# Attention over edges: one-hots computed by ScalarE, and a weighting that reads the probabilities from PSUM

### What is the reference?

```python
q, k, v = [(x @ w).reshape(n, H, D) for w in (Wq, Wk, Wv)]
scores = jnp.einsum('ehd,ehd->eh', q[row], k[col]) / math.sqrt(D)
smax = jax.ops.segment_max(scores, col, num_segments=n)
exp = jnp.exp(scores - smax[col])
ssum = jax.ops.segment_sum(exp, col, num_segments=n)
alpha = exp / (ssum[col] + 1e-08)
out = jax.ops.segment_sum(v[row] * alpha[..., None], col, num_segments=n)
```

### Which lines change?

The one-hot is no longer one comparison on VectorE. ScalarE computes for each tile the distance |column - rel| and then, for the group of four, max(0, 1 - distance), into the same buffer; for this it has a new buffer for the distances and a constant 1. It does so at the end of each of its steps, two groups ahead, before the exponential where there is one. VectorE's weighting takes its second operand, the probabilities, from the PSUM tile `ps_b` in place of the copy in `rhs`; the copy is still made, since the sums need it, and the weighting still waits for it. TensorE overwrites `ps_b` only after the weighting of the half before.

```diff
@@ -1057,8 +1057,10 @@
         keys = sb("e_keys", [P, 2, HALF, C])
+        apart = sb("e_apart", [P, 2, QT, P])
         hot = sb("e_hot", [P, 2, HALF, P])
         hot_t = sb("e_hot_t", [P, 2, QT, P])
+        one = sb("e_one", [P, 1])
...
+        apart_ok = sem("e_apart_ok")
@@ -1189,6 +1192,21 @@
 
         @block.scalar
         def _(act):
+            def one_hot(i, u):
+
+                j, h, q = i * U + u, u // 4, u % 4
+                if not early(i, u, 2):
+                    act.wait_ge(hot_ok, j - 1)
+                for k in range(QT):
+                    last = nc.scalar.activation(apart[:, u % 2, k, :], g.column[:, :], ACT.Abs,
+                                                bias=g.rel[:, bass.ds(j * QT + k, 1)], scale=-1.0)
+                last.then_inc(apart_ok, 1)
+                if not early(i, u, U):
+                    act.wait_ge(summed, 2 * (j - U + 1))
+                act.wait_ge(apart_ok, j + 1)
+                nc.scalar.activation(hot[:, h, QT * q:QT * q + QT, :], apart[:, u % 2, :, :], ACT.Relu, bias=one[:, 0:1],
+                                     scale=-1.0).then_inc(hot_ok, 1)
+
             def copy_hot(i, u):
                 j = i * U + u
                 act.wait_ge(turned, j + 1)
@@ -1219,6 +1237,8 @@
                         copy_back(*ahead(i, u, -4))
                 if not early(i, u, 6):
                     store(*ahead(i, u, -6))
+                if not late(i, u, 2):
+                    one_hot(*ahead(i, u, 2))
                 if u % 4 == 3:
                     n = 2 * i + u // 4
                     act.wait_ge(diff_ok, n + 1)
@@ -1226,6 +1246,9 @@
                         act.wait_ge(backed, n)
                     nc.scalar.activation(prob[:, :], diff[:, :], ACT.Exp).then_inc(exp_ok, 1)
 
+            act.wait_ge(zeroed, 1)
+            one_hot(0, 0)
+            one_hot(0, 1)
             copy_hot(0, 0)
             groups(act, step)
             copy_back(NG // U - 1, 4)
@@ -1236,15 +1259,6 @@
 
         @block.vector
         def _(v):
-            def one_hot(i, u):
-
-                j, h, q = i * U + u, u // 4, u % 4
-                if not early(i, u, U):
-                    v.wait_ge(summed, 2 * (j - U + 1))
-                v.tensor_tensor(hot[:, h, QT * q:QT * q + QT, :], g.column[:, :].unsqueeze(1).broadcast_to([P, QT, P]),
-                                g.rel[:, bass.ds(j * QT, QT)].unsqueeze(2).broadcast_to([P, QT, P]),
-                                ALU.is_equal).then_inc(hot_ok, 1)
-
             def add(i, u, m):
 
                 j, b = i * U + u, u % 2
@@ -1267,7 +1281,8 @@
                     v.wait_ge(copied, 2 * i + h + 1)
                 v.tensor_tensor(rhs[:, h, ts, 0:C].rearrange("p t (x d) -> p t x d", d=HD),
                                 qv[:, h, ts, C:2 * C].rearrange("p t (x d) -> p t x d", d=HD),
-                                rhs[:, h, ts, C:C + HEADS].unsqueeze(3).broadcast_to([P, QT, HEADS, HD]),
+                                ps_b[:, 0, QT * HEADS * q:QT * HEADS * (q + 1)].rearrange("p (t x) -> p t x", x=HEADS)
+                                .unsqueeze(3).broadcast_to([P, QT, HEADS, HD]),
                                 ALU.mult).then_inc(weighted, 1)
 
             def scores(i, u):
@@ -1307,8 +1322,6 @@
                 q = u % 4
                 if not early(i, u, 5):
                     add(*ahead(i, u, -5), 0)
-                if q != 3 and not late(i, u, 2):
-                    one_hot(*ahead(i, u, 2))
                 if not early(i, u, 5):
                     add(*ahead(i, u, -5), 1)
                 if q < 2 and not early(i, u, 4):
@@ -1318,14 +1331,11 @@
                     weigh(bi, bu + q + 1)
                 scores(i, u)
                 if q == 3:
-                    if not late(i, u, 2):
-                        one_hot(*ahead(i, u, 2))
                     maxima(i, u)
 
+            v.memset(one[:, :], 1.0)
             v.memset(out[:, 1, QT - 1, :], 0.0).then_inc(zeroed, 1)
             v.wait_ge(zeroed, 1)
-            one_hot(0, 0)
-            one_hot(0, 1)
             groups(v, step)
             for u in range(4, U):
                 weigh(NG // U - 1, u)
@@ -1360,7 +1370,7 @@
                 n = 2 * i + u // 4
                 pe.wait_ge(exp_ok, n + 1)
                 if not early(i, u, 4):
-                    pe.wait_ge(copied, n)
+                    pe.wait_ge(weighted, 4 * n)
                 nc.tensor.transpose(ps_b[:, 0, :], prob[:, :], g.ident[:, :])
                 nc.tensor.transpose(ps_b[:, 1, :], top_end[:, :], g.ident[:, :]).then_inc(backed, 1)
 
```

### What did one profiled run look like?

The page is one execution under the profiler, slowest core; times in us unless marked ns, Lnnn a source line. Parts: engine busy times, 40 slices in busy tenths (PEclk is TensorE's granted clock), DMA queues, the critical chain, the costliest instruction groups (busy, mean ns, idle before and its releaser), DMA issues. The chain is left out here.

```text
span 5198.1 us, 102058 instructions
## 1 busy us (share of the span) xinstructions
PE 3757.7 (72%) x17661; PEld 2934.9 (56%) x17661; DVE 4106.2 (79%) x10871; ACT 1691.1 (33%) x4033; POOL 3662.2 (70%) x3821
## 2 busy tenths in 40 slices
PE   6777777777778777777666766767767676763887
PEld 4555555555555555555565655666656665662665
DVE  4888888888888888876588888888788888883887
ACT  4444444444444444435211111111111111111776
POOL 3777777777777777741577777777777777772676
PEclk8898888888898888889888888888888888886999
DMA  6665445454454444456677777777777777772221
GB/s 196 195 196 171 149 154 155 151 155 153 151 158 151 154 154 151 154 156 194 181 220 216 218 223 219 217 218 222 217 216 224 219 215 215 219 214 75 67 71 51
DMA packets 1040004, 914.02 MB, mean 176 GB/s; under 512 B 147571, under 2 KB 956199, under 8 KB 1039951
## 3 DMA queue, kind: packets, MB, share of 16 engines
q0 software_dynamic: 134992, 334.41, 23.0%
q10 hardware_dynamic: 439632, 340.91, 20.0%
q1 hardware_dynamic: 465327, 238.13, 15.8%
HBM read 516.21 MB, written 396.77 MB: 176 GB/s over the span
## 5 line engine op out<-in xcount | busy, mean ns | idle before, releaser
L612 POOL DMA_INDIRECT c_x<-table_f,c_idx x1664 | 1673.2, 1006 | 559.9 <-issue 507.0
L1185 POOL DMA_INDIRECT e_qv<-table_qv,e_idx x1664 | 1655.2, 995 | 526.2 <-issue 494.2
L771 PE MATMUL c_ps_s<-c_msg,c_hot 128*128 128x256 f32 x3328 | 1019.7, 460 | 481.6 <-DVEq L721 450.4
L771 PEld LDWEIGHTS c_ps_s<-c_msg,c_hot 128*128 128x128 f32 x3328 | 707.5, 223 | 750.3 <-DVE c_out L731 600.5
L1374 PE MATMUL e_ps_o<-e_rhs,e_hot 128*128 128x144 f32 x3328 | 661.9, 338 | 511.3 <-DVE e_out L1258 330.1
L1374 PEld LDWEIGHTS e_ps_o<-e_rhs,e_hot 128*128 128x128 f32 x3328 | 520.1, 218 | 640.2 <-DVE e_out L1258 589.0
L731 DVE SCALAR_TENSOR_TENSOR c_out<-c_out,same_block,c_ps_s 128x256 f32<-128x256 f32 x1664 | 785.8, 472 | 7.0 <-DMA table_sums<-c_out 6.5
L1258 DVE SCALAR_TENSOR_TENSOR e_out<-e_out,same_block,e_ps_o 128x144 f32<-128x144 f32 x1664 | 600.8, 361 | 219.8 <-DMA table_sums<-e_out 73.7
L1197 ACT ACTIVATE e_hot_t<-e_ps_t 128x512 f32<-128x512 f32 x416 | 247.4, 595 | 1170.1 <-PE e_ps_t L1344 1111.1
L1355 PE MATMUL e_ps_k<-e_keys,e_hot_t 128*128 128x128 f32 x3328 | 564.9, 326 | 3.6 <-DMA e_keys<-table_k 3.6
L624 ACT ACTIVATE c_hid<-c_ps_h 128x256 f32<-128x256 f32 x416 | 159.4, 383 | 1198.5 <-PE c_ps_h L751 1166.2
(11 more groups left out here) (237 smaller groups left out, 4588.7 us busy)
## 6 DMA issues: line engine op xcount, KB each, us to landing
table_sums<-c_out ACTq DMA_DIRECT2D x416, 512.0 KB
table_sums<-e_out ACTq DMA_DIRECT2D x416, 288.0 KB
e_keys<-table_k SPq DMA_DIRECT2D x1664, 64.0 KB
c_attr<-in_attr SPq DMA_DIRECT2D x1664, 4.0 KB
c_x<-table_f,c_idx POOLq DMA_INDIRECT x1664
e_qv<-table_qv,e_idx POOLq DMA_INDIRECT x1664
table_resets<-reset SPq DMA_DIRECT2D x8, 1664.0 KB, 7.4
e_reset<-table_resets SPq DMA_DIRECT2D x104, 128.0 KB
```

The costliest lines, as they stand in the source:

```text
L612: gp.indirect_dma_start(x_src[:, u % 4, k, :], None, g.f0, bass.IndirectOffsetOnAxis(ap=idx[:, h, c:c + 1], axis=0)).then_inc(gathered[u % ...
L771: last = nc.tensor.matmul(ps_s[u % 2][k // 2][:, W0 * (k % 2):W0 * (k % 2) + W0], hot[:, u % 2, k, :], msg[:, u % 2, k, :], start=True, st ...
L1185: gp.indirect_dma_start(qv[:, h, c, :], None, g.qv, bass.IndirectOffsetOnAxis(ap=idx[:, h, c:c + 1], axis=0)).then_inc(gathered[h][q], 16)
```

### What were the times without the change?

| what | before |
|---|---|
| time, median of 3 runs | 5,197.41 us (5,193.79 to 5,198.24) |
| the profiled execution: its time, its span | 5,199.85 us, 5,198.1 us |
| busy over the span: TensorE, VectorE, ScalarE, GpSimd | 72%, 79%, 33%, 70% |
| busy from 2,700 to 4,550 us (attention): TensorE, VectorE, ScalarE, GpSimd | 1,276.8, 1,495.3, 268.8, 1,416.1 us |
| in that window: granted TensorE clock, DMA share | 0.83, 0.75 |

### What did the forecast say?

GpSimd, issuing one gather after another, was taken to bound the attention stage; shorter gathers give 75 to 82 us at most, less about a tenth, counted as 70 us, hence 5,127 us, between 5,108 and 5,172.

### What happened to the run time?

Run time went down by 1.6%.

The changed kernel took 5,112.09 us (median of 6 runs, 5,108.77 to 5,117.56) against 5,196.70 us for the kernel before in the same session (median of 6, 5,188.23 to 5,200.03): a ratio of 0.984, 95% interval 0.9829 to 0.9852, or 84.6 us less. The profiled execution after has a span of 5,111.8 us.

The account below looks back on a forecast made before the run.

Parts of the forecast that it names:

- Relief of VectorE buys nothing by itself: Attention stage: taking 0.68 us a group off VectorE would by itself buy nothing, since the other engines follow GpSimd.
- A gather is held by a VectorE operation with two SBUF operands: Attention stage: a gather starting mid one-hot takes 1.21 us, mid addition 0.95 us; the change removes one-hot and weighting holds.
- The size of that term: Attention gathers no longer held: 45 to 49 ns by 1,664 gathers, 75 to 82 us at most.
- The scan and the masking that stay on VectorE keep about a tenth: Attention stage: these remaining VectorE operations keep about a tenth of the gathers' gain, so 70 us is counted.
- The ring through ScalarE: Attention: copy, one-hot, transposes; at 5.4 us a group the stage loses 80 us, time 5,280 us; chance of slower 0.06.

### Why was the prediction right, and where it was off?

**The cause.** The gain comes from the gathers of the attention stage, which GpSimd issues one after another and which set its pace. They were busy for 1,655.2 us before and 1,574.6 us after: 80.6 us of the 84.6. What made them long were VectorE's one-hot and its weighting, each of which reads two operands from SBUF: a gather that starts while one of them runs is held. The cause is shown: with both operations left on VectorE, but each reading one operand from PSUM, the kernel took 5,111.77 us, as with the whole change (5,112.09 us; against the kernel before of its own session the ratio is 0.985 in the one case and 0.984 in the other), at a mean gather of 947 ns against 995 before.

**Relief of VectorE buys nothing by itself: right.** The prediction said that 0.68 us a group less on VectorE would bring nothing. With one operand of each operation moved to PSUM and VectorE's full load kept (4.18 us a group, 4.20 before) the kernel took 5,111.77 us, no more than the whole change took with the lighter load (3.69 us, 5,112.09 us). And with the one-hot on ScalarE but the weighting still from SBUF, VectorE was as light (3.70 us a group), yet the kernel took 5,158.43 us.

**A gather is held by a VectorE operation with two SBUF operands: right.** It was read from two gathers, 1.21 us beside a one-hot and 0.95 us beside an addition. A count over 1,680 us of the stage before bears it out: 288 of the 321 gathers that start in a one-hot or a weighting were held (longer than 946 ns by over 20 ns), for 61.2 of 61.9 us of all extra time, and none of the 644 that start in an addition, a score's product or a reduction. The Trainium skill's page "SBUF — State Buffer", section "Who interferes with whom", says that VectorE's second SBUF input comes through a read interface that GpSimd shares. The trace agrees as to which operations hold a gather.

**The size of that term: right.** 45 to 49 ns by 1,664 gathers was put at 75 to 82 us at most; measured were 80.6 us. The two figures it was taken from, 0.994 and 0.95 us, differ by 44 ns, which would be 73 us; the trace's median gather, 946 ns, gives 48 ns and 80 us. The whole kernel gained 84.6 us, more than that "at most"; what lies beyond the gathers is told under "The rest".

**"The scan and the masking that stay on VectorE keep about a tenth": mis-sized.** That was some 8 us. These are VectorE's backward scan for the maxima and the masking behind it, which also read two operands from SBUF, and the extra time left after the change was 1.5 us in 1,680 us of the stage, all of it in the two. Of 1,343 gathers, 47 start in one of them and 20 are held, by 0.08 us on average, against 0.21 us for a held gather before. I had gone by their share of the two-SBUF time. But a gather was held for no longer than what was left of the operation, so a short one (0.42 and 0.29 us here) holds fewer gathers and each for less: less than in proportion. With this term at its measured size the forecast of 5,127 us would have been about 5,121 us. Of the 9 us from there to 5,112.09 us, some 5 are the gathers again (80.6 us where that sum has 76), and the others lie outside of them, where the prediction had counted nothing.

**The rest.** The change in span (86.3 us between the two profiled executions) is 80.7 us in the stretch of the gathers, 9.7 us that the stage began earlier, and 4.1 us lost behind its last gather. The 9.7 us I take for spread between executions, as the convolution ahead of it is unchanged; no run isolates it. The convolution's last gather started at 2,275.9 us before and 2,266.2 us after. It started at 2,266.2 us with only the one-hot moved to ScalarE, at 2,263.0 us with only the weighting's operand moved to PSUM, and at 2,272.3 us with both operations on VectorE and reading PSUM.

**The ring through ScalarE that could have made it slower: it did not bind.** The fear was that ScalarE's one-hot, TensorE's transposes of it and ScalarE's copy of these, each waiting for the one before, would take longer a group than GpSimd's gathers. Four distances of 390 ns and a clipped difference of 722 ns a group took ScalarE from 33% to 49% of the span, and it still waited 297.8 us of 1,750 us for TensorE's transposes ahead of its copies. GpSimd's pace, 4 by 1.25 us, or 5.0 us a group, left room for the ring: its idle time ahead of the gathers stayed at 525.9 us, from 526.2.

### What carries over to other kernels?

Where GpSimd's gathers set the pace, look at the spread of their durations before their mean: one long beside a VectorE operation, one short beside another, tells what to move. Putting one operand of each long VectorE operation in PSUM was enough here, and it needed no other engine; take the long operations first, since the short ones held few gathers. And relieving an engine that waits for another is worth only what it takes out of the other's way.

### What did the runs show of the hardware?

- It is the start of a gather that counts. In the kernel before, one-hots that began while a gather ran took 679 to 708 ns (median 683) and weightings 679 to 721 ns (median 684), so a running gather hardly makes them longer; and a weighting that begins after the gather does it no harm (with the one-hot alone moved to ScalarE, one gather took 1.44 us beside two weightings, longer by the first only).
- When the two begin almost together, VectorE can be the one that is held. Of the 832 one-hots and weightings before, 13 took 708 to 753 ns; each began between 30 ns ahead of a gather and 13 ns behind it, and those gathers took 942 to 947 ns.
- The hold is a little shorter than what is left of the operation: by 0.12 to 0.13 us for each of the 288 gathers held by a one-hot or a weighting in 1,680 us of the stage before. Examples are 0.26 us with 0.39 us left of the one-hot that the prediction read (it began at 3,501.20 us and took 0.68 us, the gather began at 3,501.49 us), and 0.49 us with 0.62 us left in the gather of 1.44 us.
- Reading one operand from PSUM cost VectorE nothing here: the one-hot took 682 ns from PSUM and 684 ns from SBUF, the weighting 680 and 685 ns.
